# One convolution tap of the last two chunks: from VectorE to a diagonal matmul on TensorE

**Trace summary.** One profiled execution on the slowest core, in us unless ns is written; L12 is line 12 of the kernel. 1 busy time (PEld: TensorE's weight loads), 2 busy tenths in 40 slices (PEclk: granted clock), 3 DMA queues, 4 the chain that ended last, 5 costly groups with the idle time before them and its releaser, 6 DMA issues.

```text
span 1059.6 us, 9577 instructions
## 1 busy us (share of the span) xinstructions
PE 959.4 (91%) x2416; PEld 431.9 (41%) x2416; DVE 839.5 (79%) x1191; ACT 384.0 (36%) x616; POOL 614.1 (58%) x542
## 2 busy tenths in 40 slices
PE   7868886859999999959989999889999999999997
PEld 3323322514334445424334445434444464444443
DVE  5698798799999795999999796999999864444443
ACT  3535554334444343434444343444444211111111
POOL 2358567378778883478778792699999800000000
PEclk8989999979999999979999999989999999999998
DMA  4211120434444452434444453345555423444431
GB/s 165 71 55 55 52 82 30 129 105 132 145 136 142 140 152 86 152 100 150 135 135 151 135 164 116 96 152 174 177 176 172 135 84 115 125 130 131 132 127 50
DMA packets 84507, 129.57 MB, mean 122 GB/s; under 512 B 11740, under 2 KB 32860, under 8 KB 84324
## 3 DMA queue, kind: packets, MB, share of 16 engines
q1 hardware_dynamic: 84144, 128.41, 39.0%
q10 hardware_dynamic: 308, 0.54, 0.2%
HBM read 126.01 MB, written 2.90 MB: 122 GB/s over the span
## 4 chain that ended last, share of the span: by engine, by line
PE 66%; DVE 22%; issue 6%; ACT 3%; DMA 1%; POOL 1%; DVEq 0%; SPq 0%; ACTq 0%; POOLq 0%
PE bank L1303 18%; PE bank L1281 17%; PE bank L1292 17%; DVE states L948 8%; DVE d_bu L933 6%; PE bank L1343 3%; PE bank L1252 2%; PE bank L1212 2%; PE bank L1320 1%; POOL prod L476 1%; DVE bank L906 1%; PE bank L1178 1%; DVE bank L965 1%; DVE act L956 1%; ACT bank L620 1%
## 5 line engine op out<-in xcount | busy, mean ns | idle before, releaser
L476 POOL TENSOR_TENSOR prod<-states,c_repl 128x512 f32<-128x512 f32 x256 | 324.5, 1273 | 174.1 <-DVE states L948 170.3
L948 DVE TENSOR_TENSOR_SCAN states<-bank,carry,d_bu 128x512 f32<-128x512 f32 x248 | 312.0, 1271 | 7.1 <-ACT bank L612 4.5
L612 ACT ACTIVATE bank<-dt,a_neg 128x512 f32<-128x512 f32 x256 | 175.4, 690 | 257.0 <-DVE states L948 256.7
L1281 PE MATMUL bank<-h_moe,w_gu 128*128 128x512 f32 x512 | 249.0, 609 | 19.3 <-DVE inter L975 18.8
L485 POOL TENSOR_TENSOR y<-y,prod 128x512 f32<-128x512 f32 x192 | 251.1, 1308 | 21.8 <-issue 0.6
L1292 PE MATMUL bank<-h_moe,w_gu 128*128 128x512 f32 x512 | 246.2, 604 | 17.0 <-DVE bank L965 17.0
L1303 PE MATMUL bank<-inter,w_down 128*128 128x512 f32 (+1 forms) x528 | 249.0, 594 | 1.4 <-DVE inter L975 1.4
L626 ACT ACTIVATE act<-bank 128x512 f32<-128x512 f32 x132 | 78.6, 595 | 275.5 <-PE bank L1281 250.7
L1281 PEld LDWEIGHTS bank<-h_moe,w_gu 128*128 128x128 f32 x512 | 95.8, 194 | 151.4 <-issue 150.9
L1292 PEld LDWEIGHTS bank<-h_moe,w_gu 128*128 128x128 f32 x512 | 98.3, 193 | 143.0 <-issue 121.2
L1303 PEld LDWEIGHTS bank<-inter,w_down 128*128 128x128 f32 (+1 forms) x528 | 100.3, 191 | 125.2 <-issue 124.8
(11 more groups left out here) (144 smaller groups left out, 539.5 us busy)
## 6 DMA issues: line engine op xcount, KB each, us to landing
w_gu<-pair_w SPq DMA_DIRECT2D x132, 256.0 KB, 2.7
w_rep<-w_scratch SPq DMA_DIRECT2D x264, 128.0 KB, 3.2
w_down<-pair_w SPq DMA_DIRECT2D x132, 128.0 KB, 2.6
b_rep<-bc_scratch SPq DMA_DIRECT2D x64, 256.0 KB, 3.9
c_repl<-bc_scratch SPq DMA_DIRECT2D x64, 256.0 KB, 3.9
x_tok<-x_in SPq DMA_DIRECT2D x4, 512.0 KB, 3.7
out_dram<-x_mid SPq DMA_DIRECT2D x4, 512.0 KB, 2.8
w_in<-in_proj SPq DMA_DIRECT2D x1, 1024.0 KB, 5.9
```

Of the source, the lines that this page charges most:

```text
L476: nc.gpsimd.tensor_tensor(prod[:, r, e, :], states[:, hf, d, :], c_repl[:, hf, :], ALU.mult).then_inc(prod_done[hf], 1)
L612: nc.scalar.activation(da_bank(p, i, e)[:], dt[p % 2][:, d, :], ACT.Exp, scale=a_neg[:, d, bass.ds(i * HALVES + c // 2, 1)]).then_inc(da_r ...
L948: v.tensor_tensor_scan(states[:, hf, d, :], da_bank(p, i, e)[:], d_input[:, e, :], carry[:, d, bass.ds(i * HALVES + hf, 1)], ALU.mult, ALU ...
L1281: last = mm(gate_ps[q][:], w_gu[:, s, k * 2 * P:k * 2 * P + P], h_moe[:, k, :], start=(k == 0), stop=(k == KH - 1))
```

**Timings so far.**

| | us |
|---|---|
| median of 3 runs | 1062.72 (1061.3 to 1063.09) |
| the profiled execution | 1061.39, span 1059.6 |
| TensorE matmuls busy | 959.4 (91%) |
| VectorE busy | 839.5 (79%) |
| ScalarE busy | 384.0 (36%) |
| GpSimd busy | 614.1 (58%) |
| the chain that ended last | TensorE 66%, VectorE 22%, issue 6% |

**Reference program.**

```python
def attn(h, in_proj_w, conv_w, conv_b, x_proj_w, dt_proj_w, dt_proj_b, A_log, D, out_proj_w):
    proj = jnp.einsum('blh,ph->blp', h, in_proj_w)              # 2048 tokens, 256 -> 1024
    u, gate = jnp.split(proj, 2, axis=-1)
    uc = jnp.swapaxes(u, 1, 2)
    conv = jax.lax.conv_general_dilated(uc, conv_w, window_strides=(1,), padding=[(K - 1, 0)],
                                        dimension_numbers=('NCH', 'OIH', 'NCH'), feature_group_count=512)  # K = 4
    u = jax.nn.silu(conv + conv_b[None, :, None])
    dt_r, Bm, Cm = jnp.split(jnp.einsum('bdl,pd->blp', u, x_proj_w), [128, 144], axis=-1)
    dt = jax.nn.softplus(jnp.einsum('blr,dr->bld', dt_r, dt_proj_w) + dt_proj_b)
    def step(state, xs):
        dt_t, B_t, C_t, u_t = xs
        dA = jnp.exp(dt_t[:, :, None] * -jnp.exp(A_log)[None])
        state = dA * state + (dt_t * u_t)[:, :, None] * B_t[:, None, :]
        return (state, jnp.einsum('bdn,bn->bd', state, C_t))
    ...
    y = (y + u * D) * jax.nn.silu(gate)
    return jnp.einsum('bld,hd->blh', y, out_proj_w)

def ffn(x, ...):                                                # 64 experts, top 8, and a shared one
    ...
    gu = jnp.einsum('nh,eih->nei', x, gu_w)
    inter_w = jax.nn.silu(gate) * up * W[:, :, None]
    out = jnp.einsum('nei,ehi->nh', inter_w, dp_w)
    ...

h = _layernorm(x) * (1 + ca) + sa
x = x + ga * attn(h, ...)
h = _layernorm(x) * (1 + cb) + sb
x = x + gb * ffn(h, ...)
```

**Change tried.** For the third and fourth chunk the oldest tap (tap 0) is a matmul of TensorE with a diagonal matrix, as it is for the second chunk already. TensorE issues it in its piece of the slot in which VectorE adds the taps, and VectorE waits for it on a new semaphore, first_tap_added, before it adds taps 1 and 2. The four diagonal matrices of tap 0 stay in a buffer of their own, first_tap, since the others lie in the room of the expert weights. The second chunk's convolution keeps its three matmuls.

```diff
--- before.py
+++ after.py
@@ -114,6 +114,7 @@
         dt_low = sb("dt_low", [R, T])
         bc_low = sb("bc_low", [2 * N, T])
         tmp_b = sb("tmp_b", [P, DB, T])
+        first_tap = sb("first_tap", [P, DB, P])
         tmp_c = sb("tmp_c", [P, DB, T])
 
         ga_tmp = z_gate[:, 0:1, 0:H]
@@ -131,6 +132,8 @@
         d_diag = w_rep[:, :, 0:P]
 
         def conv_diag(b, tap):
+            if tap == 0:
+                return first_tap[:, b, :]
             return w_gu[:].rearrange("p s n -> p (s n)")[:, bass.ts(b * (TAPS - 1) + tap, P)]
         act = sb("act", [P, 2, T])
         inter = sb("inter", [P, 2, T])
@@ -233,6 +236,7 @@
         tap_ready = sem("tap_ready")
         conv_ready = sem("conv_ready")
         diag_ready = sem("diag_ready")
+        first_tap_added = sem("first_tap_added")
         u_th_ready = sem("u_th_ready")
         u_ready = sem("u_ready")
         y_started = sem("y_started")
@@ -902,7 +906,8 @@
                     ps = piece_bank(c * ROUND + KH + b)
                     if k == conv_slot and c != 1:
                         dve.wait_ge(tap_ready, c * DB + b + 1)
-                        for tap in range(TAPS - 1):
+                        dve.wait_ge(first_tap_added, (c - 2) * DB + b + 1)
+                        for tap in range(1, TAPS - 1):
                             ins = v.scalar_tensor_tensor(ps[:], u_raw[:, b, tap:tap + T], w_conv[:, b, tap:tap + 1],
                                                          ps[:], ALU.mult, ALU.add)
                             if tap < TAPS - 2:
@@ -1235,13 +1240,14 @@
                             pe.wait_ge(piece_read, reads(first + KH))
                             pe.wait_ge(conv_in, 16 * 3)
                         in_proj_piece(first + KH + b, b)
-                    if c == 1 and k == conv_slots(c, b)[2]:
+                    if c >= 1 and k == conv_slots(c, b)[2]:
                         pe.wait_ge(tap_ready, c * DB + b + 1)
                         pe.wait_ge(diag_ready, DB * (TAPS - 1))
-                        for tap in range(TAPS - 1):
+                        taps = TAPS - 1 if c == 1 else 1
+                        for tap in range(taps):
                             last = mm(piece_bank(first + KH + b)[:], conv_diag(b, tap), u_raw[:, b, tap:tap + T],
-                                      start=False, stop=(tap == TAPS - 2), skip_group_check=True)
-                        last.then_inc(conv_ready, 1)
+                                      start=False, stop=(tap == taps - 1), skip_group_check=True)
+                        last.then_inc(conv_ready if c == 1 else first_tap_added, 1)
                 if k in (17, 23):
                     index = first + (KH + DB if k == 17 else PIECES - 1)
                     piece_free(index)
```

**Estimate beforehand.** VectorE was taken to set the pace in the convolution blocks of the third and fourth chunk, TensorE just behind. 1062.7 us before, 29 of wait and 12 of lower clock were put down as 1103 us, range 1089 to 1114.

**Effect.** Run time went up by 4.4%.

| | us |
|---|---|
| before the change | 1062.01 (1060.91 to 1063.09, 4 runs) |
| changed | 1108.55 (1107.83 to 1109.34, 4 runs) |
| ratio | 1.0441, 95% interval 1.0426 to 1.0457: slower by 46.5 us |

The account below looks back on a forecast made before the run.

Parts of the forecast that it names:

- What bounds the blocks: Convolution blocks of the third and fourth chunk: VectorE sets the pace, 13.41 us a block; TensorE just behind, pausing 1.15 us.
- The wait: VectorE, ready at 270.27, waits 4.4 us for the tap's matmul behind gate, down and up; its taps end 3.6 us later.
- It does not come back: The two engines hold each other: a period of 17.05 us for 13.41, 3.64 us in each of eight blocks, 29 us.
- The pause and the clock: TensorE stands still some 4.1 us each period; about half of 2.6 us of lost clock a block, 12 us in all.
- Sum: Whole kernel: 1062.7 + 29 + 12 = 1103 us, range 1089 to 1114 us; slower had a chance of 0.96.
- The other side: If the matmul ran ahead of the up group, hiding VectorE's wait, each block would save 0.77 us: 1057 us.

**Why the prediction was right.**

The main cause: TensorE works its program in order, and the tap's matmul stood behind the gate, down and up groups of its slot, while VectorE's next instruction needed it. So VectorE waited, TensorE then paused 4.18 us for VectorE, and its clock fell behind each pause. With only a wait of VectorE for the up group of the slot put into the kernel before, and no matmul added, the kernel took 1107.65 us (one run), the changed one 1108.55; with the same matmul at the same place but VectorE's taps ahead of it, so that they do not wait for it, it took 1058.25 us, less than the 1060.96 us of the kernel before beside it.

- **What bounds the blocks.** The prediction had VectorE as pacemaker with 13.41 us from block to block, and TensorE just behind, with a pause of 1.15 us. The run in which TensorE adds its tap last bears it out: with a tap less on VectorE and the matmul in TensorE's pause, blocks took 13.1 and 12.9 us.
- **The wait.** It said that VectorE would be ready and wait 4.4 us in the first block. Measured: ready at 271.37, started at 276.07, which is 4.7 us. It was 0.3 us short, since it ended the matmul one issue step after its start (0.86 us); VectorE started 1.14 us after the matmul did (274.93 to 276.07). "TensorE: Matmul & The Clock Gate" of the Trainium skill, section "Step-by-step: what each phase is for", says that a matmul by itself takes longer than the step between two in a stream, since its drain has nothing to overlap with. The trace agrees as far as it goes: 1.14 us to the waiting engine for a step of 0.86, with the handoff by semaphore in it.
- **It does not come back.** The prediction let the two engines hold each other and reckoned a period of 17.05 us, 3.64 us more in each of eight blocks, 29 us. The terms that it printed for this period (2.5 us from VectorE's taps to TensorE's next weighed pair, 12.9 us for the tap and seven groups of 1.72 us, a group being four gate, down or up matmuls, 1.55 us for VectorE's two taps) add up to 16.95, so 3.54 a block. With TensorE's pause filled, so that the clock stayed up, the period was 17.29 us (293.25 to 310.54 at the tap's matmul), 3.88 more than before, 31.1 us in all. Two terms were short: 0.28 us of the handoff, and 0.07 us because the first group behind a pause takes 1.79 us to the start of the next and not 1.72. Nothing of it was made good later: in the changed kernel the last scan comes 46.8 us late, as much as the scans right after the eighth block.
- **The pause and the clock.** It said pauses of about 4.1 us: they were 4.18. It had 2.6 us as the full cost of the lower clock behind one pause, took about half of it for each block without giving a reason, and put down 12 us for eight, where half of 2.6 times eight is 10.4. Measured: all eight pauses brought the clock down to half speed, the two groups after each took 1.45 to 3.09 us longer, 17.3 us in all, and 15.4 us came back when the pauses were filled. This is the term that was mis-sized most: about 1.9 us a block, where 1.3 to 1.5 had been put down. The 2 us between 17.3 and 15.4 can be placed: 0.6 us is the 0.07 us that the first group takes behind any pause, also at full clock, and of the 1.7 and 1.4 us that remain behind the fourth and the eighth pause, the last of each stretch, only 1.0 and 0.7 us reached the scans. "TensorE: Matmul & The Clock Gate" of the Trainium skill, section "HAM oscillation — how this bites in real kernels", tells of this mechanism, a wait between bursts of matmuls after which the next burst starts at the lower clock. Five of the eight pauses agree, with a gate group of up to 3.75 us for 1.88; behind the other three the group began at full clock, and the clock fell 0.8 to 1.2 us later.
- **Sum.** 31.1 us of wait and 15.3 us of clock are the 46.4 us by which the two stretches grew. The prediction's 1062.7, 29 and 12 add up to 1103.7, put down as 1103; 1108.55 lies in its range of 1089 to 1114. Both terms were too low, so no error hid another.
- **The other side.** It gave 1057 us for the case in which the wait is hidden because the matmul runs ahead of the up group, with 0.77 us saved a block. That case did not come true: with the matmul moved up to right behind the gate group VectorE still waited 1.2 to 1.8 us a block, and the kernel took 1064.46 us, 0.42% over the kernel before. With the order in the bank turned round the taps wait for nothing, and the gain was 0.34 us a block, 1058.25 us: ScalarE waits for the matmul instead, and VectorE then stands still 0.17 to 0.67 us a block behind ScalarE.

**What to carry to other kernels.**

Before work is given from one engine to another, look where the new instruction stands in the receiving engine's program and when the giver needs its result: 0.86 us of matmul, placed two groups too late, cost 5.8 us a block. Where the operation allows it, let the engine that is ahead add its part last, so that the pacemaker's own part waits for nobody, and look who reads the result next; the same matmul then gave 0.26% instead of costing 4.4%. And price a new wait on TensorE twice, for the time that it stands still and for the clock that it loses behind it (here 3.88 and 1.9 us a block).

**What the runs showed of the hardware.**

- A pause of 4.18 us in a stretch in which TensorE was otherwise working brought the granted clock to 0.50 each of eight times, in three of them only 0.8 to 1.2 us after the matmuls had begun again. The extra time behind it scattered between 1.45 and 3.09 us though the pauses were alike. Pauses of 0.74 and 1.15 us in the same stretches left the groups behind them at full clock.
- A pause need not be as long as that. In the kernel before, one of 2.30 us, with a pause of 1.30 us and short transposes shortly ahead of it, also had four matmuls at half speed behind it, 3.68 us for 1.88:

```profile
452.44 3.68 PE L1212 MATMUL bank<-h_attn,w_in 128*128 128x512 f32 x4 [2.30 <-DVE z_gate L880]
```

- Matmuls of zeros in bf16, added into a running fp32 sum in PSUM, kept the clock at 1.00 through the pause, at 0.29 us of idle time left.
